# Split operands for the second batch's values, three output buffers, and a new spacing of loads

### What does this kernel compute?

```python
# x: (2, 1024, 512); 16 heads of 32
q1, k1, q2, k2, v = (heads(x @ w.T) for w in (q1_w, k1_w, q2_w, k2_w, v_w))
attn1 = softmax(q1 @ k1.T / sqrt(32)); attn2 = softmax(q2 @ k2.T / sqrt(32))
out = (attn1 - lam[head] * attn2) @ v
x = layernorm(x + merge_heads(out) @ o_w.T)
# ternary_quant(w): s = mean(|w|); clip(round(w / s), -1, 1) * s
g = silu(x @ w1q.T) * (x @ w3q.T)          # hidden width 1365, padded to 1408
x = layernorm(x + g @ w2q.T)
```

### What was edited?

Values of batch 1 become eight jobs of 128 tokens by all 512 value columns, each of twelve products (high and low parts of tokens and of the four groups' value weights), placed after the query and key jobs of group 0; the split value weights lie where the raw tokens lay. The raw tokens of batch 1 are loaded sooner, since group 3's values of batch 0 come earlier in their group, and split one unit sooner; the low parts are made two to a unit. Job outputs go round three buffers in place of two. The sums of the feed-forward weights start eight units later, the ternary chunks come fifteen units to eight, and the three feed-forward weight copies are issued three units apart.

```diff
 MATS = 4
+ALL_V = MATS + 1
...
 SUMS = 16
+OUT_RING = 3
...
 CHUNK = N_TERN // TERN_CHUNKS
-TOTAL_SLOT = 31
+TOTAL_SLOT = 39
...
             jobs += head
+            v_first = order[:2] + order[6:8] + order[2:6] + order[8:]
+            jobs += [(b, g, m, tb) for g in range(1, NG) for m, tb in (v_first if g == NG - 1 else order)]
         else:
-            jobs += [(b, g, 4, tb) for g in range(NG) for tb in range(2)]
             order = [(m, tb) for m in (1, 0, 3, 2) for tb in range(2)]
-        jobs += [(b, g, m, tb) for g in range(1 - b, NG) for m, tb in order]
+            for g in range(NG):
+                jobs += [(b, g, m, tb) for m, tb in order]
+                if g == 0:
+                    jobs += [(b, 0, ALL_V, t) for t in range(SC)]
...
     for p, (b, g, m, tb) in enumerate(jobs):
-        if (b, g, m) not in first:
-            first[b, g, m] = p
-            mats.append((b, g, m))
-        last[b, g, m] = p
+        for w in [(b, k, m) for k in range(NG)] if m == ALL_V else [(b, g, m)]:
+            if w not in first:
+                first[w] = p
+                mats.append(w)
+            last[w] = p
     return jobs, slots, mats, [first[k] for k in mats], [last[k] for k in mats]
 JOBS, JOB_SLOT, W_LIST, W_FIRST, W_LAST = projection_plan()
 W_OF_JOB = [W_LIST.index(k[:3]) for k in JOBS]
-N_SPLIT = [sum(m < MATS for _, _, m in W_LIST[:i]) for i in range(len(W_LIST) + 1)]
+N_SPLIT = [sum(m != MATS for _, _, m in W_LIST[:i]) for i in range(len(W_LIST) + 1)]
...
-    SIZE = 4 * 3 * KC * S + 4 * 3 * W_RING * KC * P + 4 * 3 * 2 * 512
+
+    SIZE = 4 * 3 * KC * S + 4 * 3 * W_RING * KC * P + 4 * 2 * OUT_RING * 512
     def __init__(self, nc, ctx):
         sb, _ = scopes(nc, ctx)
-        self.x_raw = sb("p_x_raw", [P, KC, S], F32)
+        with ExitStack() as place:
+            self.x_raw = place.enter_context(nc.sbuf_tensor("p_x_raw", [P, KC, S], F32))
+        self.wv_hi = sb("p_wv_hi", [P, KC, D], F32R)
+        self.wv_lo = sb("p_wv_lo", [P, KC, D], F32R)
         self.x_hi = sb("p_x_hi", [P, KC, S], F32R)
         self.x_lo = sb("p_x_lo", [P, KC, S], F32R)
         self.w_raw = sb("p_w_raw", [P, W_RING, KC, P], F32)
         self.w_hi = sb("p_w_hi", [P, W_RING, KC, P], F32R)
         self.w_lo = sb("p_w_lo", [P, W_RING, KC, P], F32R)
-        self.out_hi = sb("p_out_hi", [P, 2, 512], F32R)
-        self.out_lo = sb("p_out_lo", [P, 2, 512], F32R)
-        self.out_v = sb("p_out_v", [P, 2, 512], F32)
+        self.out_hi = sb("p_out_hi", [P, OUT_RING, 512], F32R)
+        self.out_lo = sb("p_out_lo", [P, OUT_RING, 512], F32R)
...
         xs = slice(tb * 512, (tb + 1) * 512)
-        if m < MATS:
+        if m == ALL_V:
+            tile = slice(tb * P, (tb + 1) * P)
+            w += NG - 1
+            products = [(bank, xp[:, c, tile], wv[:, c, :], k == c == 0, k == 2 and c == KC - 1)
+                        for k, (xp, wv) in enumerate(((proj.x_hi, proj.wv_hi), (proj.x_hi, proj.wv_lo), (proj.x_lo, proj.wv_hi))) for c in range(KC)]
+        elif m < MATS:
...
         if part_ == 0:
-            if m < MATS:
+            if m != MATS:
...
                 pe.wait_ge(x_hi_ok, k + 1)
-            if m < MATS and k == KC:
+            if m != MATS and k == KC:
                 pe.wait_ge(w_lo_ok, N_SPLIT[w] + 1)
-            if m < MATS and k == 2 * KC:
+            if m != MATS and k == 2 * KC:
...
         act.wait_ge(w_in[r], 16 * (w // W_RING + 1))
+        _, g, m = W_LIST[w]
+        if m == ALL_V:
+            act.wait_ge(x_lo_ok, X_PARTS[2])
+            nc.scalar.activation(proj.wv_hi[:, :, g * P:(g + 1) * P], proj.w_raw[:, r], ACT.Copy).then_inc(w_hi_ok, 1)
+            return
...
         act.wait_ge(product, p + 1)
-        if p >= 2:
-            act.wait_ge(stored[p % 2], 32 * (p // 2))
-        if m == MATS:
-            nc.scalar.activation(proj.out_v[:, p % 2, 0:256], bank[:, 0:256], ACT.Copy).then_inc(got_hi, 1)
+        if p >= OUT_RING:
+            act.wait_ge(stored[p % OUT_RING], 32 * (p // OUT_RING))
+        if m >= MATS:
+            nc.scalar.activation(proj.out_hi[:, p % OUT_RING, 0:256].bitcast(F32), bank[:, 0:256], ACT.Copy).then_inc(got_hi, 1)
         else:
-            nc.scalar.activation(proj.out_hi[:, p % 2, :], bank, ACT.Copy,
+            nc.scalar.activation(proj.out_hi[:, p % OUT_RING, :], bank, ACT.Copy,
...
                 split_w_hi(act, w)
-            if u in (FIRST_X1_SLOT - 1, FIRST_X1_SLOT):
+            if u in (FIRST_X1_SLOT - 2, FIRST_X1_SLOT - 1):
                 for c in range(2):
-                    split_x_hi(act, 2 * (u - FIRST_X1_SLOT + 1) + c)
+                    split_x_hi(act, 2 * (u - FIRST_X1_SLOT + 2) + c)
...
         dve.wait_ge(got_hi, p + 1)
-        if m == MATS:
-            nc.vector.tensor_copy(proj.out_v[:, p % 2, 256:512], bank[:, 256:512]).then_inc(got_lo, 1)
+        if m >= MATS:
+            nc.vector.tensor_copy(proj.out_hi[:, p % OUT_RING, 256:512].bitcast(F32), bank[:, 256:512]).then_inc(got_lo, 1)
         else:
-            nc.vector.scalar_tensor_tensor(proj.out_lo[:, p % 2, :], bank, SCORE_SCALE if m % 2 == 0 else 1.0,
-                                           proj.out_hi[:, p % 2, :].bitcast(F32), ALU.mult, ALU.subtract).then_inc(got_lo, 1)
+            nc.vector.scalar_tensor_tensor(proj.out_lo[:, p % OUT_RING, :], bank, SCORE_SCALE if m % 2 == 0 else 1.0,
+                                           proj.out_hi[:, p % OUT_RING, :].bitcast(F32), ALU.mult, ALU.subtract).then_inc(got_lo, 1)
...
-        if FIRST_X1_SLOT < u <= FIRST_X1_SLOT + KC:
-            split_x_lo(dve, u - 1 - FIRST_X1_SLOT)
+        if u in (FIRST_X1_SLOT - 1, FIRST_X1_SLOT):
+            for c in range(2):
+                split_x_lo(dve, 2 * (u - FIRST_X1_SLOT + 1) + c)
...
         pool.wait_ge(w_hi_ok, N_SPLIT[w] + 1)
+        _, g, m = W_LIST[w]
+        if m == ALL_V:
+            columns = slice(g * P, (g + 1) * P)
+            nc.gpsimd.tensor_tensor(proj.wv_lo[:, :, columns], proj.w_raw[:, r], proj.wv_hi[:, :, columns].bitcast(F32),
+                                    ALU.subtract).then_inc(w_lo_ok, 1)
+            return
...
         if w >= W_RING:
-            if W_LIST[w - W_RING][2] < MATS:
+            if W_LIST[w - W_RING][2] != MATS:
                 sp.wait_ge(w_lo_ok, N_SPLIT[w - W_RING + 1])
             else:
                 sp.wait_ge(product, W_LAST[w - W_RING] + 1)
         sp.dma_start(proj.w_raw[:, w % W_RING].rearrange("p c f -> p (c f)"),
-                     w5[g, :, m * KC * P:(m + 1) * KC * P]).then_inc(w_in[w % W_RING], 16)
+                     w5[g, :, min(m, MATS) * KC * P:(min(m, MATS) + 1) * KC * P]).then_inc(w_in[w % W_RING], 16)
...
                 sp.dma_start(qk[b, m, lo, g * P:(g + 1) * P, tb * 512:(tb + 1) * 512],
-                             stage[:, p % 2, :].bitcast(F32)).then_inc(stored[p % 2], 16)
+                             stage[:, p % OUT_RING, :].bitcast(F32)).then_inc(stored[p % OUT_RING], 16)
+        elif m == ALL_V:
+            for c in (1, 0):
+                sp.dma_start(vs[b, tb * P:(tb + 1) * P, c * 256:(c + 1) * 256],
+                             proj.out_hi[:, p % OUT_RING, c * 256:(c + 1) * 256].bitcast(F32)).then_inc(stored[p % OUT_RING], 16)
         else:
             for c in (1, 0):
                 sp.dma_start(vs[b, tb * 512 + c * 256:tb * 512 + (c + 1) * 256, g * P:(g + 1) * P].rearrange("(q p) f -> p q f", p=P),
-                             proj.out_v[:, p % 2, c * 256:(c + 1) * 256].rearrange("p (q f) -> p q f", q=2)).then_inc(stored[p % 2], 16)
+                             proj.out_hi[:, p % OUT_RING, c * 256:(c + 1) * 256].bitcast(F32).rearrange("p (q f) -> p q f", q=2)).then_inc(stored[p % OUT_RING], 16)
     def wait_for_stores(sp, b, g, mats, tbs):
         needed = max(p for p, (jb, jg, m, tb) in enumerate(JOBS) if (jb, jg) == (b, g) and m in mats and tb in tbs)
-        for r in range(2):
-            sp.wait_ge(stored[r], 32 * len(range(r, needed + 1, 2)))
+        for r in range(OUT_RING):
+            sp.wait_ge(stored[r], 32 * len(range(r, needed + 1, OUT_RING)))
...
         b, g = i // (NQB * NG), i % NG
-        wait_for_stores(sp, b, g, (MATS,), (0, 1))
+        wait_for_stores(sp, b, 0 if b else g, (ALL_V if b else MATS,), range(SC))
...
-    def load_ffn_weights(sp):
-        sp.wait_ge(product, len(JOBS))
-        for r in range(2):
-            sp.wait_ge(stored[r], 32 * len(JOBS) // 2)
-        for m, w in ((0, 2), (1, 1)):
-            sp.dma_start(ffn.w13[:, m].rearrange("p c f -> p (c f)"), wq[w]).then_inc(w13_in, 16)
-        sp.dma_start(ffn.w2[:].rearrange("p c d -> p (c d)"), wq[0]).then_inc(w2_in, 16)
+    def load_ffn_weights(sp, k):
+
+        if k == 0:
+            sp.wait_ge(product, len(JOBS))
+            for r in range(OUT_RING):
+                sp.wait_ge(stored[r], 32 * len(range(r, len(JOBS), OUT_RING)))
+        if k < 2:
```

(26 more changed lines are left out.)

### What did one profiled run look like?

The page is one execution under the profiler, slowest core; times in us unless marked ns, Lnnn a source line. Parts: engine busy times, 40 slices in busy tenths (PEclk is TensorE's granted clock), DMA queues, the critical chain, the costliest instruction groups (busy, mean ns, idle before and its releaser), DMA issues.

```text
span 1258.5 us, 30570 instructions
## 1 busy us (share of the span) xinstructions
PE 1190.6 (95%) x11482; PEld 952.6 (76%) x11482; DVE 998.3 (79%) x1857; ACT 1026.1 (82%) x2009; POOL 974.9 (77%) x650
## 2 busy tenths in 40 slices
PE   9798999899999999969999999999999999999898
PEld 8586887788777778758788787787787887877653
DVE  3487887797988997758888898898898888888643
ACT  3587888877878888869899899898998998999530
POOL 2577888667887889868889888898888888989332
PEclk9898999999999999979999999999999999999999
DMA  7969896865598686854174453432473534420300
GB/s 242 261 182 256 245 234 205 248 166 162 183 276 262 203 250 184 264 125 107 35 172 122 107 135 86 121 105 62 112 171 94 127 89 116 104 66 17 105 1 34
DMA packets 129810, 189.97 MB, mean 151 GB/s; under 512 B 13120, under 2 KB 70720, under 8 KB 129280
## 3 DMA queue, kind: packets, MB, share of 16 engines
q1 hardware_dynamic: 129664, 188.02, 54.2%
HBM read 133.57 MB, written 54.39 MB: 149 GB/s over the span
## 4 chain that ended last, share of the span: by engine, by line
PE 58%; ACT 18%; issue 8%; DVE 7%; DMA 6%; SPq 2%; ACTq 0%; POOL 0%; POOLq 0%; DVEq 0%
PE psum L447 14%; PE psum L460 13%; PE psum L473 10%; ACT e L675 9%; PE psum L505 7%; ACT mixT L683 5%; PE psum L555 4%; DVE nmax L849 3%; PE psum L618 3%; PE psum L530 3%; DMA qk_parts<-p_out_hi 2%; PE psum L629 2%; DMA v_st<-v_rows 1%; PE psum L542 1%; ACT f_th L735 1%
## 5 line engine op out<-in xcount | busy, mean ns | idle before, releaser
L849 DVE TENSOR_REDUCE nmax<-psum 128x1 f32<-128x1024 f32 x512 | 623.9, 1219 | 139.5 <-PE psum L460 137.1
L675 ACT ACTIVATE e<-psum,nmax 128x1024 f32<-128x1024 f32 x512 | 582.5, 1138 | 82.4 <-DVE nmax L849 78.1
L1125 POOL TENSOR_TENSOR e<-e 128x1024 f32<-128x1024 f32 x254 | 603.4, 2376 | 21.2
L1122 POOL TENSOR_SCALAR e<-e,coef 128x1024 f32<-128x1024 f32 x254 | 284.5, 1120 | 176.4 <-DVE coef L860 173.4
L460 PE MATMUL psum<-k_st,q_st 96*128 96x512 f32 x1024 | 365.1, 438 | 36.9 <-ACT e L675 36.4
L683 ACT ACTIVATE mixT<-psum 128x512 f32<-128x512 f32 x512 | 318.7, 623 | 47.9 <-PE psum L473 45.4
L473 PEld LDWEIGHTS psum<-ident,e 128*128 128x128 f32 x2048 | 259.6, 142 | 70.6 <-issue 2.8
L473 PE MATMUL psum<-ident,e 128*128 128x128 f32 x2048 | 311.6, 275 | 0.7 <-ACT mixT L683 0.7
L460 PEld LDWEIGHTS psum<-k_st,q_st 96*128 96x128 f32 x1024 | 172.6, 194 | 82.3 <-ACT e L675 41.8
L505 PE MATMUL psum<-mixT,v_st 128*32 128x128 f32 x4096 | 140.6, 279 | 6.1 <-DMA v_st<-v_rows 6.1
L505 PEld LDWEIGHTS psum<-mixT,v_st 128*32 128x32 f32 x4096 | 105.9, 111 | 28.3 <-issue 24.2
(11 more groups left out here) (116 smaller groups left out, 1268.4 us busy)
## 6 DMA issues: line engine op xcount, KB each, us to landing
k_st<-qk_parts SPq DMA_DIRECT2D x189, 256.0 KB, 5.1
q_st<-qk_parts SPq DMA_DIRECT2D x189, 128.0 KB, 3.0
q_raw<-in_wff SPq DMA_DIRECT2D x48, 352.0 KB, 4.3
qk_parts<-p_out_lo SPq DMA_DIRECT2D x64, 256.0 KB, 2.6
qk_parts<-p_out_hi SPq DMA_DIRECT2D x64, 256.0 KB, 3.3
p_w_raw<-in_w SPq DMA_DIRECT2D x40, 256.0 KB, 5.7
v_st<-v_rows SPq DMA_DIRECT2D x16, 512.0 KB, 5.6
w_ternary<-q_tern SPq DMA_DIRECT2D x24, 176.0 KB, 5.2
```

The source lines that it names most:

```text
L675: nc.scalar.activation(e[:, n % E_RING, a, :], score_bank[a].rearrange("p b k -> p (b k)"), ACT.Exp, bias=nmax[:, a, n % 2:n % 2 + 1], acc ...
L849: nc.vector.tensor_reduce(nmax[:, a, n % 2:n % 2 + 1], score_bank[a], axis=AX.XY, op=ALU.max, negate=True).then_inc(maxed[a], 1)
L1122: nc.gpsimd.tensor_scalar(e[:, n % E_RING, 1, :], e[:, n % E_RING, 1, :], coef[:, n % SUMS:n % SUMS + 1], 1.0, ALU.mult, ALU.mult).then_in ...
L1125: nc.gpsimd.tensor_tensor(e[:, n % E_RING, 0, :], e[:, n % E_RING, 0, :], e[:, n % E_RING, 1, :], ALU.add).then_inc(blended_pool, 1)
```

### How fast was the old version?

| | before |
|---|---|
| median of 3 runs | 1255.41 us (1253.77 to 1257.96) |
| profiled execution, its own time | 1260.25 us |
| profiled execution, span | 1258.5 us |
| PE / PEld busy | 1190.6 us (95%) / 952.6 us (76%) |
| DVE busy | 998.3 us (79%) |
| ACT busy | 1026.1 us (82%) |
| POOL busy | 974.9 us (77%) |
| chain that ended last | PE 58%, ACT 18%, issue 8%, DVE 7%, DMA 6% |

### Faster or slower?

Run time stayed within half a per cent, down by 0.41%.

The changed kernel takes 1250.96 us (median of 5 runs, 1249.28 to 1252.82) beside 1255.76 us for the kernel before on the same chip (also 5 runs, 1253.77 to 1258.18); the ratio is 0.9959, 95% interval 0.9941 to 0.9977. It is faster, by about 5 us, where 16 us were forecast. The profiled execution took 1252.82 us, its span is 1251.0 us.

What follows compares the result with a forecast made beforehand. No one engine bounds the attention units; each is a loop of scores, maximum, exponential and scores again, lengthened by PE's side job. Sum: 6 + 8 + 7 - 5 = 16 us saved, so 1239.5 us, range 1229 to 1250.

Steps and rivals of the forecast that it cites:

- The value jobs: Second batch's values: twelve split-operand products replace sixteen plain fp32 ones; eight jobs lose about 0.75 us each, 6 us saved.
- The third output buffer: ScalarE's waits for stores of the job two earlier: a third buffer removes most, counted as 8 us of 17.1.
- Spacing the copies of the feed-forward weights: At the v load: it comes behind 1.4 MB only, instead of all three matrices (4.3 MB); 7 us saved.
- The charge of 5 us for what is added: Weight splits, token splits two to a unit, denser ternary work and later sums, some where VectorE is nearly full: 5 us lost.

### Why was the prediction wrong?

The forecast was 16 us faster, 1239.5 us; measured were 1250.96 us, 5 us faster (ratio 0.9959, interval 0.9941 to 0.9977). What made the kernel faster are the third output buffer (7.5 us when it alone is put in) and the spaced copies of the feed-forward weights (5.9 us alone). What kept it at 5 us is the new form and place of the values: no gain in itself, 2.6 us slower alone, and in the whole change it pushed the output-weight splits into sixteen units that grew by 6.3 us, of which 5.1 us went again when these splits alone were moved on (2.1 us came back where they then stood). A unit is here one of the 256 steps of attention, 128 queries of one head against all keys, about 4.5 us long; the ternary work is the rounding of the feed-forward weights in 24 pieces, done beside it. The direction was right, and two of the three gains came near their size when put in alone; the third was a cost, and what it displaced was not foreseen.

**The value jobs (forecast: 6 us saved) are the step that failed.** With this part alone, that is split operands for the values, their weight splits and the earlier tokens, the kernel became 2.6 us slower (ratio 1.0021, interval 1.0006 to 1.0036). The forecast had taken units of 5.4 us in the stretch of the value jobs, and of 4.76 us behind it, as the price of those jobs. But VectorE's four splits of the second batch's tokens stood in the first four of these units, 7.45 us between the maxima. When the splits moved two units forward, units 40 to 44 grew by 4.4 us and units 44 to 48, now with query and key jobs, shrank by 4.3 us. Over units 48 to 64, with five value jobs before and seven in the new form after, the value part alone took 78.8 beside 79.0 us. The page of before could have said so. Its matmul groups by kind of job are, first the three products of queries and keys, last the plain values:

```profile
L447 PE MATMUL psum<-p_x_hi,p_w_lo 128*128 128x512 f32 x256 | 85.2, 418 | 0.0
L447 PE MATMUL psum<-p_x_hi,p_w_hi 128*128 128x512 f32 x256 | 77.3, 423 | 8.0 <-DVE o_lo L903 7.1
...
L447 PE MATMUL psum<-p_x_lo,p_w_hi 128*128 128x512 f32 x256 | 70.7, 398 | 0.0
...
L447 PE MATMUL psum<-p_w_raw,p_x_raw 128*128 128x128 f32 x512 | 62.1, 276 | 1.1 <-DVE o_lo L903 1.0
```

62.1 us over 16 value jobs are 3.9 us of TensorE each, 233.2 us over 64 others are 3.6 us: in TensorE's matmul time eight jobs had about 2 us to give, not 6.

**The largest cost that the forecast did not have: work displaced into GpSimd's time.** The output weights are put where the raw tokens lie, so they can be split only when the last value job is done. Values placed behind group 0's queries and keys end eleven slots later, and VectorE's four output-weight splits moved from units 58, 62, 66 and 70 to 69, 73, 77 and 81. There they took 1.64 to 1.80 us each, where three of the four had taken 0.69 to 0.71 us (the other 1.44), because they started 1.1 to 1.25 us before the end of GpSimd's 2.4 us add, and those three 0.15 us before it. Units 68 to 84 grew by 6.3 us, to 83.3 us. With only these splits moved on, to units where no ternary work is left, they took 78.2 us, and the kernel was about 5 us faster than the changed one by the ratios (0.9918, interval 0.9897 to 0.9940, beside 0.9959), 3 us by the traces. This move takes the splits away from ternary pieces and, for three of the four, from GpSimd's add as well; the ratio doesn't tell the two apart. Two comparisons of single units do: where VectorE ran the same sequence in the same unit, and the split started 0.15 or 0.88 us before the add's end, the unit took 4.61 or 5.34 us; and of the four splits moved on, the one that met the add cost its unit 1.7 us, the others at most 0.4. A split inside the add is not always a loss: some units stayed at 4.6 us with one. The Trainium skill, "SBUF — State Buffer", section "SBUF: two separate sides", says that a VectorE instruction with two SBUF inputs and a GpSimd instruction that reads SBUF share a port pair as an exclusive lock, and the later one waits for the whole of the earlier. The trace agrees: a split that started 1.1 us before the end of GpSimd's add ended 0.55 us after it. So did all 24 output-weight splits that start inside an add in seven of the traces: each ended 0.54 to 0.56 us after the add, wherever in it they had started.

**The third output buffer (forecast: 8 us of 17.1 us of store waits) came out near its size, in part by luck.** Alone it saved 7.5 us (ratio 0.9940, interval 0.9917 to 0.9962). All the store waits went, and the reason for a discount was right: three early ones, 7.7 us, turned into a wait for weights that was 5.1 us longer. But in the traces the stretches with store waits gave back only 4.2 us; 4.6 us more came from a shorter hole at the v load, which the forecast had put under another term.

**Spacing the copies of the feed-forward weights (forecast: 7 us) was right.** Alone it saved 5.9 us (ratio 0.9953, interval 0.9936 to 0.9970), and in the changed kernel the wait for v is gone.

**The charge of 5 us for what is added was near the extra cost in size, by luck, since it was for other pieces.** It named the denser ternary work, the later sums, the token splits two to a unit and the added weight splits. The token splits only moved their cost: units 40 to 48 took 41.7 beside 41.5 us with the value part alone. Ternary work and sums alone come out even (ratio 1.0002, interval 0.9989 to 1.0015: 5.1 us longer in units 48 to 84, 3.4 us shorter in units 0 to 40), and putting them back in the changed kernel shows no clear gain (0.9940, interval 0.9919 to 0.9961). The later sums, charged as a cost, went with shorter units each time. The output-weight splits, worth about 5 us, were not in the charge.

What stays open: the four parts alone add up to 10.5 us saved (7.5 + 5.9 - 0.3 - 2.6), the whole saves 5. The traces show two ways in which they don't add. A collision of splits and GpSimd depends on the phase between the engines: in the value part alone units 68 to 84 took 79.7 us, with the third buffer and the spaced weights beside it 83.3 us, and a unit with the same VectorE sequence was 7.3 us long at clock 1.00 and 8.8 us when the clock then fell to 0.55. And units 103 to 105, with the hole at the v load, took 17.3 us in the profiled execution before, but 12.7 us with three buffers alone and the weights still issued at once, so up to 4.6 us of the buffers' gain may be counted in that of the spaced weights as well. How much each is worth was not measured, and each of these figures is of one execution.

### What carries over to other kernels?

Before a long stretch is put down to the job that stands in it, list everything that stands in the same units, and divide the job's own busy time by its count. When a job moves, follow what may start only when it is done: its buffers' next users move too, and may fall on another engine's long instruction. Look at both VectorE and GpSimd before placing a two-input VectorE piece between two steps of a tight loop; here moving four such pieces away from ternary work, three of them to where GpSimd was idle, was worth about 5 us, as much as the whole measured gain.

### What did the runs show of the hardware?

- The same VectorE instruction, 128x512 fp32 with two SBUF inputs, took 0.68 to 0.69 us with GpSimd idle. Where it started inside GpSimd's 2.4 us add, it ended 0.54 to 0.56 us after the add, in 24 of 24 cases: 0.68 to 0.71 us when it started about 0.15 us before the add's end, 1.25 to 1.86 us when it started 0.7 to 1.3 us before it. GpSimd's time grew as well: its subtraction of 128x512 had a median of 1.29 us in the changed kernel and took 1.71 us both times that it started beside such a split, 0.6 us before the split's end.
- A pile-up on VectorE of 5 us, with TensorE busy for 2.72 us of it, was followed by 5 us at a mean granted clock of 0.66. In the kernel with later splits the same place stayed at 1.00, and in the kernel that has only the value part of the change a like pile-up (TensorE busy 2.69 of 4.97 us) was followed by 1.00 too, so it does not always bring the fall.
- Removing a store wait early in the kernel was followed by a longer wait for the next load (9.3 us in place of 4.2); the DMA engines were 92% busy from 20 to 60 us in both.
